# A graph network kernel: the dense chain cut into quarter ticks between the tiles of the first edge pass

### What is the reference?

```python
# layer 0: edges summed to their destination, scaled by 1/sqrt(degree); residual and layer norm
m = x[src] @ W[:256] + edge_attr_256 @ W[256:]
h = segment_sum(m * norm[dst][:, None], dst, 50000) + h_bias
x = layernorm(x + h)
# two attention layers over the same edges (4 heads of 64), relu between them
def conv(x):
    q, k, v, e = x @ Wq + bq, x @ Wk + bk, x @ Wv + bv, edge_attr_128 @ We + be
    alpha = sum_c(q[dst] * (k[src] + e)) / 8
    alpha = softmax of alpha over the edges of each destination
    return segment_sum((v[src] + e) * alpha, dst, 50000) + x @ Ws + bs
out = layernorm(x + conv2(relu(conv1(x))))
```

### Which lines change?

The dense chain is cut into quarters `(k, q)` of a tick, each step of the chain taking its input from the tick before, and `quarters(...)` deals 412 quarters over 107 steps of the first edge pass (3.85 to a step, after the tile's own work on each engine). The remaining quarters stand between steps of the scan for the last slots (8) and in the two softmaxes (2 each). The halves of the first product (`h_product`) and of the second (`y_product`) alternate. The row of a slot's destination (`dst_at`) is no longer gathered from a map in memory, 100 gathers, but found by a backward scan over the slots of a tile, joined across tiles through three small TensorE steps. In the attention edge passes q is read from PSUM by the product itself, so ScalarE copies 256 columns in place of 512; the softmax and combining passes use banks 5 to 7, the latter three banks in place of four.

```diff
+FIRST_QUARTER, LAST_QUARTER = -8, 4 * (GROUPS + 6)
+IN_ROWS, IN_SOFTMAX = 8, 2
+IN_COMBINE = 0
+FOR_EDGES = LAST_QUARTER - 2 * IN_SOFTMAX - IN_COMBINE - IN_ROWS
+FIRST_STEP, EDGE_STEPS = -3, TILES + 7
...
+        TOT_BANK, TB = bank[5:8], 3
...
+        def quarters(start, count, i, parts):
+            for n in range(start + count * i // parts, start + count * (i + 1) // parts):
+                yield n // 4, n % 4
...
         # gpsimd
-                elif k < 3 * TILES:
-                    t = (k - TILES) // 2
-                    index, at = ((src_idx, src_at), (dst_idx, dst_at))[k % 2]
-                    gather(at[:, t:t + 1], node_map, index[:, t:t + 1], MAP, map_read)
+                elif k < 2 * TILES:
+                    t = k - TILES
+                    gather(src_at[:, t:t + 1], node_map, src_idx[:, t:t + 1], MAP, map_read)
...
         # scalar
-            for o in range(-2, TILES + 3):
-                rhs(o - 1)
-                degree(o - 2)
-                deviations(o + 2)
-                normalise(0, o + 2, o + 2)
-                h_high(o)
-                x1_high(o + 1)
-                g_high(o + 1)
-                normalise(1, o - 2, o + 2)
+            def dense(k, q):
+                if q == 0:
+                    deviations(k)
+                    normalise(0, k - 1, k)
+                elif q == 1:
+                    h_high(k - 3, 0)
+                elif q == 2:
+                    normalise(1, k - 5, k)
+                else:
+                    h_high(k - 3, 1)
+                    x1_high(k - 2)
...
         # vector
-            for o in range(-3, TILES + 3):
-                factors(o + 2)
-                g_rows(o - 2)
-                moments(0, o + 3, o + 3)
-                h_low(o)
-                x1_low(o + 1)
-                g_low(o + 1)
-                ...
-                y_rows(o - 1, 0)
-                y_rows(o - 1, 1)
-                moments(1, o - 1, o + 3)
+            def dense(k, q):
+                if q == 0:
+                    factors(k)
+                    moments(0, k, k)
+                    y_rows(k - 4, 0)
+                elif q == 1:
+                    h_low(k - 3, 0)
+                elif q == 2:
+                    y_rows(k - 4, 1)
+                    moments(1, k - 4, k)
+                else:
+                    h_low(k - 3, 1)
+                    x1_low(k - 2)
+            def first_pass(o):
+                g_rows(o - 2)
+                g_low(o + 1)
+                ...
+            for i in range(EDGE_STEPS):
+                first_pass(FIRST_STEP + i)
+                for k, q in quarters(FIRST_QUARTER, FOR_EDGES - FIRST_QUARTER, i, EDGE_STEPS):
+                    dense(k, q)
...
+            step(nc.vector.tensor_tensor_scan(r_last[:, ::-1], m_same[:, 1, ::-1], r_x[:, ::-1], -BIG, ALU.min, ALU.max))
+            for k, q in quarters(at, IN_ROWS, 0, 3):
+                dense(k, q)
+            dve.wait_ge(r_ends, 1)
...
+            for k, q in quarters(at, IN_ROWS, 2, 3):
+                dense(k, q)
+            dve.wait_ge(r_rows, 1)
+            nc.vector.tensor_scalar(dst_at[:, :], S_BANK[2][:, 0:TILES], float(SLOTS), None, ALU.add).then_inc(rows_known, 1)
...
-                    nc.vector.tensor_tensor(e_prod[:, :], e_prod[:, :], e_qsv[:, b, 0:D], ALU.mult).then_inc(prod, 1)
+                    nc.vector.tensor_tensor(e_prod[:, :], QS_BANK[t % 2][:, 0:D], e_prod[:, :], ALU.mult).then_inc(prod, 1)
...
         # tensor
-            for o in range(-1, TILES + 1):
-                h_product(o)
-                x1_transposes(o + 1)
-                g_transposes(o + 1)
-                y_product(o - 1, 0)
-                messages(o)
-                y_product(o - 1, 1)
-                g_sums(o - 1)
+            def dense(k, q):
+                if q == 0:
+                    y_product(k - 4, 0)
+                elif q == 1:
+                    h_product(k - 3, 0)
+                elif q == 2:
+                    y_product(k - 4, 1)
+                else:
+                    h_product(k - 3, 1)
+                    x1_transposes(k - 2)
+            def first_pass(o):
+                g_transposes(o + 1)
+                messages(o)
+                g_sums(o - 1)
```

More of the change, by code:

```diff
@@ L112, in build @@
         m_dst = sb("m_dst", [TILES, P + 2], I32)
-        m_area = d_x.rearrange("p b n -> p (b n)")[0:TILES, 0:M_DB * GD]
-        m_same = m_area[:, 0:2 * P].rearrange("t (r s) -> t r s", r=2)
-        m_a, m_f, m_r = (m_area[:, (1 + i) * H * P:(2 + i) * H * P] for i in range(3))
+        m_same = sb("m_same", [TILES, 2, P])
+        m_area = e_sd.rearrange("p b r d -> p (b r d)")[0:TILES, :]
+        m_a, m_f, m_r = (m_area[:, i * H * P:(i + 1) * H * P] for i in range(3))
         m_end = sb("m_end", [TILES, P])
@@ L128, in build @@
         IN_BANK, AE_BANK, KV_BANK, QS_BANK = bank[0:2], bank[2:4], bank[4:6], bank[6:8]
-        TOT_BANK = bank[0:4]
+        S_BANK = bank[5:8]
+        TOT_BANK, TB = bank[5:8], 3
         def early(t, lo, n):
@@ L287, in store_z @@
                 sp.dma_start(rows_of(z_table, SLOTS + t * P), e_z[:, t % EB, :]).then_inc(table_out[t % EB], 16)
-            for o in range(-3, TILES + 4):
+            def dense(k, q):
+                if q == 0:
+                    store_y(k - 6)
+                    if k + 2 >= 4:
+                        load_x(k + 2)
+            def first_pass(o):
                 if o + 3 < TILES:
@@ L295, in _ @@
                     load_row(o + 2)
-                if o + 5 >= 4:
-                    load_x(o + 5)
                 store_src(o + 1)
-                store_y(o - 2)
                 store_z(o - 3)
+            for i in range(EDGE_STEPS):
+                first_pass(FIRST_STEP + i)
+                for k, q in quarters(FIRST_QUARTER, FOR_EDGES - FIRST_QUARTER, i, EDGE_STEPS):
+                    dense(k, q)
+            at = FOR_EDGES
+            for k, q in quarters(at, IN_ROWS, 0, 1):
+                dense(k, q)
+            at += IN_ROWS
             sp.wait_ge(g_T, TILES)
@@ L345, in _ @@
                         store_hs(t - 1)
+                for k, q in quarters(at, IN_SOFTMAX, 0, 1):
+                    dense(k, q)
+                at += IN_SOFTMAX
                 all_landed(sp, sv_out, (l + 1) * TILES)
@@ L369, in _ @@
                         store_h(t - 3)
+                        for k, q in quarters(at, IN_COMBINE, t + 3, TILES + 7):
+                            dense(k, q)
+                if l == 0:
+                    at += IN_COMBINE
         @block.gpsimd
@@ L438, in _ @@
                 if o >= 0:
-                    for k in range(3):
-                        node_rows_step(3 * o + k)
+                    for k in range(2):
+                        node_rows_step(2 * o + k)
+            for i in range(EDGE_STEPS):
+                for k, q in quarters(FIRST_QUARTER, FOR_EDGES - FIRST_QUARTER, i, EDGE_STEPS):
+                    dense(k, q)
+                if i == 0:
+                    pool.wait_ge(pads_done, 1)
+                    pool.wait_ge(index_in, 48)
+                    pool.wait_ge(idx_step, 3)
+                    pool.wait_ge(numbers_done, NUMBERS)
+                first_pass(FIRST_STEP + i)
+            at = FOR_EDGES
+            for k, q in quarters(at, IN_ROWS, 0, 1):
+                dense(k, q)
+            at += IN_ROWS
             for l in range(2):
@@ L508, in _ @@
                         scatter_out(t - 5)
+                    else:
+                        for k, q in quarters(at, IN_COMBINE, t + 3, TILES + 9):
+                            dense(k, q)
+                if l == 0:
+                    at += IN_COMBINE
             all_landed(pool, o_out, TILES)
@@ L563, in h_high @@
                     act.wait_ge(y_psum, 2 * (g - 1))
-                for m in range(2):
-                    act.wait_ge(h_psum, 2 * g + m + 1)
-                    nc.scalar.activation(d_hT[:, g % 2, HI, m * GROUP:(m + 1) * GROUP], H_BANK[m][:, :], ACT.Relu).then_inc(hT_hi, 1)
+                act.wait_ge(h_psum, 2 * g + m + 1)
+                nc.scalar.activation(d_hT[:, g % 2, HI, m * GROUP:(m + 1) * GROUP], H_BANK[m][:, :], ACT.Relu).then_inc(hT_hi, 1)
             def x1_high(g):
@@ L688, in finish @@
                                              bias=e_rs[:, b, 1, 0:1], scale=e_rs[:, b, 0, 0:1]).then_inc(o_done, 1)
-                for t in range(TILES + 4):
-                    carry(t)
+                for t in range(-3, TILES + 4):
+                    carry(t + 1)
                     if l:
@@ L761, in h_low @@
                     dve.wait_ge(y_psum, 2 * (g - 1))
[L762 to L766, removed]
+                dve.wait_ge(hT_hi, 2 * g + m + 1)
+                c = slice(m * GROUP, (m + 1) * GROUP)
+                nc.vector.scalar_tensor_tensor(d_hT[:, g % 2, LO, c], H_BANK[m][:, :], 0.0, d_hT[:, g % 2, HI, c].bitcast(F32),
+                                               ALU.max, ALU.subtract).then_inc(hT_lo, 1)
```

(75 more changed lines are left out.)

184 lines of the change are left out of this document (124 added, 60 removed).

### Where does the old version spend its time?

How to read it: one execution, slowest core, us unless ns; L and a number is a source line. 1 busy time by engine, 2 the same in 40 slices (tenths; PEclk the granted TensorE clock), 3 DMA queues, 4 the chain that set the end, 5 groups by cost and what they waited for, 6 DMA issues and landing times. The chain is left out here.

```text
span 2808.4 us, 45894 instructions
## 1 busy us (share of the span) xinstructions
PE 2219.7 (79%) x12035; PEld 1761.8 (63%) x12222; DVE 2035.9 (72%) x6660; ACT 1411.8 (50%) x3395; POOL 1525.1 (54%) x1610
## 2 busy tenths in 40 slices
PE   3888888888888888878999999544459999994443
PEld 3777777777777777766878888311137777771111
DVE  7777777777777777768888999544446666668886
ACT  4566566566566556645666666322223333333443
POOL 6565655665566566536666666122234444434776
PEclk9999999999999999988999999755569999995555
DMA  4444444444444444434555555455555555544664
GB/s 157 142 143 141 143 142 147 143 146 144 148 144 143 151 144 147 138 101 148 173 165 171 171 171 171 122 163 158 164 154 167 167 165 167 166 140 148 178 176 134
DMA packets 306226, 428.62 MB, mean 153 GB/s; under 512 B 50628, under 2 KB 207440, under 8 KB 305968
## 3 DMA queue, kind: packets, MB, share of 16 engines
q1 hardware_dynamic: 262768, 335.62, 37.7%
q0 software_dynamic: 43200, 90.05, 11.9%
HBM read 244.87 MB, written 182.53 MB: 152 GB/s over the span
## 5 line engine op out<-in xcount | busy, mean ns | idle before, releaser
L1173 PE MATMUL bank<-e_rhs,e_eq 128*128 128x260 f32 x400 | 241.2, 707 | 289.6 <-issue 198.4
L1133 PE MATMUL bank<-w_qs,e_inT 128*128 128x512 f32 (+1 forms) x1800 | 435.6, 383 | 9.0 <-DVE e_atT L862 6.6
L556 ACT ACTIVATE d_x<-d_x,d_rs 128x256 f32<-128x256 f32 x784 | 407.0, 598 | 51.8 <-DVE d_rs L734 51.8
L390 POOL TENSOR_TENSOR d_x<-d_x,b_all 128x1024 f32<-128x1024 f32 x98 | 234.6, 2394 | 329.1 <-DMA d_x<-in_x 328.0
L1061 PE MATMUL bank<-w_qs,d_hT 128*128 128x256 f32 x2352 | 387.7, 315 | 0.0
L1173 PEld LDWEIGHTS bank<-e_rhs,e_eq 128*128 128x128 f32 x400 | 100.2, 311 | 429.7 <-issue 270.3
L1133 PE MATMUL bank<-w_kv,e_inT 128*128 128x512 f32 x1200 | 347.6, 425 | 0.0
L1043 PE MATMUL bank<-d_x1T,w_qs 128*128 128x512 f32 x1176 | 345.5, 440 | 1.3 <-DVE d_x1T L776 1.3
L1061 PEld LDWEIGHTS bank<-w_qs,d_hT 128*128 128x128 f32 x2352 | 336.8, 208 | 1.1
L1133 PEld LDWEIGHTS bank<-w_qs,e_inT 128*128 128x128 f32 x1800 | 308.4, 192 | 40.3
L640 ACT ACTIVATE e_qsv<-bank 128x512 f32<-128x512 f32 x200 | 119.4, 597 | 392.3 <-PE bank L1133 392.3
(11 more groups left out here) (155 smaller groups left out, 5064.2 us busy)
## 6 DMA issues: line engine op xcount, KB each, us to landing
self_val<-e_qsv SPq DMA_DIRECT2D x200, 256.0 KB, 2.7
c_in<-self_val SPq DMA_DIRECT2D x200, 256.0 KB, 2.8
d_x<-in_x SPq DMA_DIRECT2D x98, 512.0 KB, 5.6
out<-d_x SPq DMA_DIRECT2D x97, 512.0 KB, 3.2
e_row<-in_dst_rows SPq DMA_DIRECT2D x300, 64.0 KB, 3.6
e_attr<-in_attr SPq DMA_DIRECT2D x100, 128.0 KB
z_table<-e_sd SPq DMA_DIRECT2D x100, 128.0 KB, 5.5
z_table<-e_z SPq DMA_DIRECT2D x100, 128.0 KB, 3.5
```

The source lines that it names most:

```text
L390: nc.gpsimd.tensor_tensor(v, v, b0_all[:, None, :].to_broadcast([P, J, D]), ALU.add).then_inc(x_biased, 1)
L556: last = nc.scalar.activation(v, v, ACT.Identity, bias=d_rs[:, 1, which, j:j + 1], scale=d_rs[:, 0, which, j:j + 1])
L1133: last = nc.tensor.matmul(out_, cols(e_inT[:, t % 2, d, :], first + kk), w[:, p, kk, col:col + width], start=False, stop=(d, p, kk) == (HI ...
L1173: nc.tensor.matmul(TOT_BANK[t % EB][:, 0:CW], e_eq[:, t % EB, :], e_rhs[:, t % EB, :], start=True, stop=True).then_inc(c_tot, 1)
```

### What were the times without the change?

| | |
|---|---|
| time, median of 3 runs | 2811.14 us (2808.47 to 2813.16) |
| the profiled execution's own time | 2810.23 us |
| its span | 2808.4 us |
| TensorE matmul busy (PE) | 2219.7 us, 79% of the span |
| VectorE busy (DVE) | 2035.9 us, 72% |
| ScalarE busy (ACT) | 1411.8 us, 50% |
| GpSimd busy (POOL) | 1525.1 us, 54% |
| DMA | 428.62 MB, 152 GB/s over the span |

### What did the forecast say?

The prediction took the first edge pass's tick as the bound: VectorE's 9.25 us + 0.7 + 0.6, about 10.55 in place of 12.35 us, saving some 175 us. So 2811 - 175 + 20 = 2656 us, range 2610 to 2715 us.

### Did it help?

Slower: a run takes 3.2% more time than it did.

The changed kernel takes 2903.12 us (median of 4 runs, 2891.80 to 2912.88) against 2812.12 us for the kernel before (4 runs): a ratio of 1.0325, 95% interval 1.0279 to 1.0370. The forecast was 2656 us. The profiled execution took 2891.8 us, with a span of 2890.0 us, 81.6 us longer than before.

A forecast was written before the change was run, and what follows sets the result against it.

The forecast's parts named there:

- The turn-taking at the bank of the second product: First edge pass: TensorE and VectorE wait in turn, 2.03 and 2.00 us a tick; half the first product between gives TensorE other work.
- The edge tile's work wanders through the tick and should cover this remainder in about half of the positions: First edge pass, 3.85 quarters a step: of about 1.35 us VectorE waiting left per tick, edge work covers part, leaving 0.7.
- a tick of 10.55 us: First edge pass: VectorE's 9.25 us plus 0.7 and 0.6, also TensorE's busy time; saves 1.8 us on 97 ticks.
- 20 us for both: Added cost of the dense chain's longer fill and tail, and of the last-slot scan now preceding the first row gather.
- The later edge passes should hardly move: Edge passes after the first: almost no change in time expected; no size given.
- Every engine serves its quarters in a fixed order, so one late handshake stalls all: First edge pass, way to a longer time: tick stays 12.35 us, 20 us are added, 2831 us; slower given 3%.

### Why was the prediction wrong?

The forecast was 2656 us, the measured time 2903.12 us. The main cause is where TensorE's edge work stands in a step: moving its message products and sums alone behind two dense quarters gave 2729.94 us.

**The turn-taking at the bank of the second product goes away: right.** TensorE's wait for VectorE's add fell from 72.1 to 13.6 us in 500 us, and VectorE's wait for the product from 94.7 to 27.6 us.

**"The edge tile's work wanders through the tick and should cover this remainder in about half of the positions", with 0.7 us of waiting left, 0.6 us for other handshakes and a tick of 10.55 us: this step failed.** The tick measured 12.99 us against 12.35 before. The forecast took a tick as VectorE's work of 9.25 us and 1.3 us of waiting; between 500 and 1000 us VectorE worked 375.67 us, 9.76 a tick, and waited 3.23 us a tick. The edge tile doesn't fill the gaps, it makes them. Its transposes, message products and sums now stand at the head of the step on all engines at once, and the messages and the sums have one bank each. TensorE may form the next messages only after ScalarE has copied the last ones, and the next sums only after VectorE has used the last ones; both do so at the head of the same step, when they have finished the dense quarters of the step before, and these in turn hang on TensorE. So the engines empty each other's queues once a step. In the kernel before, TensorE's message products and sums stood later in its step than the work of the other two that frees their banks, and the turn-taking at the other bank was the only idle time of TensorE.

**The main cause of the missing gain is therefore the place of TensorE's edge work.** With its message products and sums alone moved behind the first two dense quarters of a step, and all else as in the changed kernel, the time fell from 2903.12 to 2729.94 us, the two waits at them (50.6 and 8.7 us in 500 us) went to 0.0 and a tick took 11.11 us. With the tile held ahead of quarter 0 a tick took 11.24 us (2764.28 us in all), and held ahead of quarter 1 it took 13.51 us (2987.52 us, one run); the changed kernel, in which the tile wanders, lies between them. Why quarter 0 is so much better was not taken apart further: the wait at the message products is nearly as long there, 1.1 us a tick against 1.3. No order that was run reached the 10.55 us. That sum also left TensorE, busy 10.56 us a tick before, no wait at all, and even at 11.11 us a tick it waited 45.6 us in 500, 1.0 us a tick, at the second product.

**"20 us for both", the longer fill and tail and the scan for the last slots: too small by 17 us.** From the last edge tile to the first row gather it took 39.9 us in place of 3.3. With four quarters to every step it took 17.9 us: so 22 us are dense ticks left over because the steps hold 3.85 quarters (with four they stand inside the pass). The rest is the scan with the two dense ticks among its steps, about 15 us more than before; how much of it the ticks alone cost was not measured apart.

**"The later edge passes should hardly move": wrong for the last one.** The part behind the last row gather grew from 305.1 to 339.0 us, because of a change in ScalarE's loop that had been left out of the reckoning: the carry (the copy of an open sum into the next tile) there runs one tile further ahead of the deviation (the square root for the output's layer norm), so the deviation waits for a load that itself waits for sums only two tiles back. With that order alone put back the kernel took 2871.77 us, 31 us less; four banks for the sums in place of three gave nothing back (2910.17 us).

**"Every engine serves its quarters in a fixed order, so one late handshake stalls all", 2831 us:** named as the way to a longer time, with a tick that stays at 12.35 us; a slower kernel was given 3%. The direction came out, but the late handshakes were at the edge tile's banks and the tick grew to 12.99 us, the 20 us were 36.6, and the last pass came on top.

### What carries over to other kernels?

When steps of two chains are interleaved on engines that work in order, write down for each one-bank handover on which side of it each engine stands at the same point of the step: if the producer's refill and the consumer's emptying both stand at the head, the engines can drain once a step. Try the refill some pieces of other work behind: here that alone was worth 173 us. Try also where in the other chain's cycle the whole tile stands: here that made 11.24 or 13.51 us a tick. And read every loop whose order changes, even by one tile: what runs ahead on an engine that works in order also holds back what stands behind it.

### What did the runs show of the hardware?

VectorE's comparison of indices (int32 to float32, SBUF to SBUF) takes 0.28 us, but 2.42 us where it meets GpSimd's bias addition. These are VectorE's and GpSimd's rows of the timeline of the changed kernel at one such place (start us, duration us):

```profile
600.79 2.42 DVE L874 TENSOR_SCALAR e_eq<-e_row,dst_f 128x128 f32<-128x128 int32 x1
```

```profile
600.75 2.37 POOL L429 TENSOR_TENSOR d_x<-d_x,b_all 128x1024 f32<-128x1024 f32 x1 [5.32 <-DMA d_x<-in_x]
```

GpSimd began 0.04 us earlier, and VectorE's instruction ended 0.09 us after GpSimd's. The Trainium skill, page "SBUF — State Buffer", section "Who interferes with whom", says that VectorE's second port pair is shared with GpSimd, that a `tensor_scalar` can use it in its two-port modes when its operands meet their conditions, and that whoever comes later waits for the whole instruction of the other; by that rule this is a block and not a slowdown, and the two ends agree with it. That this comparison ran in such a mode no run shows. It cost the changed kernel more than the one before: the mean of the comparison between 500 and 1000 us rose from 313 to 516 ns. In the stretch from 587 to 638 us, with the tile ahead of quarter 0, a step took some 12.6 us where it took 11.1 us without the meeting (250 to 305 us). It is not the main cause: with TensorE's edge work moved back the mean was still 470 ns, at 11.11 us a tick.

The other side of it was seen in the kernel before: the product of two SBUF operands took 1433 ns on average in the first attention layer, where GpSimd adds the bias to rows, and 415 ns in the second, where it doesn't. Read from PSUM, as in the changed kernel, it takes 416 ns (median, 418 at most). From first to last gather that layer nevertheless took 488.7 in place of 493.1 us: VectorE was not what it waited for.

TensorE's granted clock fell when it stood still before the scan. The chain's first product there came after 6.18 us of idling, as the timeline of the changed kernel shows; windows before, over and behind the idling follow.

```profile
1300.09 0.37 PE L1183 MATMUL bank<-bias_mm,ones_bf 128*128 128x256 bf16 x1 [6.18 <-DVE m_end L941]
1300.11 1.63 PE L1187 MATMUL bank<-w_qs,d_hT 128*128 128x256 f32 x6
```

```profile
core 0: us, PE busy (x) PEld busy (x) DVE busy (x) ACT busy (x) POOL busy (x), PEclk, DMA share, GB/s
1290.00:1294.00 4.00, 3.90 (x24) 2.89 (x22) 2.35 (x5) 2.56 (x6) 0.00 (x0) 1.00 0.01 2
1294.00:1300.00 6.00, 0.00 (x0) 0.00 (x0) 5.32 (x25) 0.90 (x2) 0.00 (x0) 0.77 0.22 87
1300.00:1303.00 3.00, 2.91 (x14) 2.85 (x15) 0.16 (x1) 2.07 (x4) 0.00 (x0) 0.50 0.00 0
```

The granted clock goes from 1.00 to 0.50, the lower level (1.2 GHz), and six matmuls take 1.63 us where they take 0.95 us at the full level (at 705.18 us, for example). The clock also has a part in what a bad place of the edge tile costs: held ahead of quarter 1, two steps behind the same wait of 1.88 us took 12.78 us at a granted clock of 1.00 and 14.33 us at 0.88. What decides between the two no run shows.
